# Half of the redirect puts behind the blocks, lookups in two alternating tiles, and the finish of a pair ahead of the dense relu

**Profile.** How to read it: one execution, slowest core, us unless ns; L and a number is a source line. 1 busy time by engine, 2 the same in 40 slices (tenths; PEclk the granted TensorE clock), 3 DMA queues, 4 the chain that set the end, 5 groups by cost and what they waited for, 6 DMA issues and landing times. The chain is left out here.

```text
span 2727.9 us, 62981 instructions
## 1 busy us (share of the span) xinstructions
PE 2546.7 (93%) x13172; PEld 2124.6 (78%) x13172; DVE 2372.0 (87%) x9130; ACT 2274.7 (83%) x8180; POOL 1640.4 (60%) x1718
## 2 busy tenths in 40 slices
PE   7999999999999999999999999999999698888886
PEld 6777777777888888888888888888888577777775
DVE  6989999998888888888888888899999799899896
ACT  6888888888888888888888888999999577777775
POOL 1035555547777777777777774454445267777775
PEclk9999999999999999999999999999999899999998
DMA  6677767677777777777777777777777566666663
GB/s 213 233 247 236 231 234 238 227 264 243 247 244 232 242 251 232 237 249 231 246 242 242 237 244 241 247 264 267 268 261 265 192 184 190 190 187 191 190 188 111
DMA packets 297254, 625.82 MB, mean 229 GB/s; under 512 B 65402, under 2 KB 170105, under 8 KB 297190
## 3 DMA queue, kind: packets, MB, share of 16 engines
q1 hardware_dynamic: 200832, 492.73, 53.2%
q0 software_dynamic: 65760, 104.47, 14.0%
q10 hardware_dynamic: 30598, 27.94, 3.1%
HBM read 340.08 MB, written 288.51 MB: 230 GB/s over the span
## 5 line engine op out<-in xcount | busy, mean ns | idle before, releaser
L760 PE MATMUL ps_z2b<-w2s_sb,hT 128*128 128x256 f32 x1560 | 376.3, 384 | 6.2 <-ACT hT L890 2.8
L760 PE MATMUL ps_z1a<-w1s_sb,xT_tile 128*128 128x256 f32 x1568 | 375.0, 382 | 3.4 <-DMA xT_tile<-xT 3.0
L665 POOL DMA_INDIRECT listing<-a_val,a_idx x224 | 218.1, 974 | 266.1 <-DVE a_idx L1262 204.5
L760 PE MATMUL ps_z2a<-w2s_sb,hT 128*128 128x256 f32 x1568 | 373.9, 381 | 4.1 <-ACT hT L890 2.5
L760 PE MATMUL ps_z1b<-w1s_sb,xT_tile 128*128 128x256 f32 x1560 | 372.0, 382 | 4.2 <-issue 3.5
L760 PEld LDWEIGHTS ps_z2b<-w2s_sb,hT 128*128 128x128 f32 x1560 | 289.0, 190 | 68.6 <-ACT hT L890 28.2
L760 PEld LDWEIGHTS ps_z2a<-w2s_sb,hT 128*128 128x128 f32 x1568 | 293.9, 190 | 58.6 <-ACT hT L890 17.0
L1207 DVE TENSOR_SCALAR o_tile<-o_tile,mv,rstd 128x256 f32<-128x256 f32 x782 | 303.3, 429 | 14.4
L760 PEld LDWEIGHTS ps_z1a<-w1s_sb,xT_tile 128*128 128x128 f32 x1568 | 283.6, 191 | 37.8 <-DMA xT_tile<-xT 3.7
L760 PEld LDWEIGHTS ps_z1b<-w1s_sb,xT_tile 128*128 128x128 f32 x1560 | 283.0, 191 | 36.5 <-issue 4.0
L1188 DVE BATCH_NORM_STATS2 stats<-o_tile 128x6 f32<-128x256 f32 x782 | 294.5, 419 | 13.4
(11 more groups left out here) (216 smaller groups left out, 6768.5 us busy)
## 6 DMA issues: line engine op xcount, KB each, us to landing
xT_tile<-xT SPq DMA_DIRECT2D x195, 512.0 KB, 5.1
x_tile<-x SPq DMA_DIRECT2D x195, 512.0 KB
h_all<-h_tile SPq DMA_DIRECT2D x195, 512.0 KB
out<-o_tile SPq DMA_DIRECT2D x195, 512.0 KB
self_x<-own ACTq DMA_DIRECT2D x201, 128.0 KB
h_all<-col_out SPq DMA_DIRECT2D x201, 128.0 KB
own<-h_all SPq DMA_DIRECT2D x201, 128.0 KB
x_own<-self_x SPq DMA_DIRECT2D x201, 128.0 KB
```

The costliest lines, as they stand in the source:

```text
L665: nc.gpsimd.indirect_dma_start(listed_at, bass.IndirectOffsetOnAxis(a_idx[n][:, q:q + 1], 0), a_val[n][:, q:q + 1], None, bounds_check=P * ...
L760: last = te.matmul(z[:, r, :], aT[:, r, h, :], w[:, h, :], start=False, stop=(r == 1 and h == H - 1), skip_group_check=seeded)
```

**Timings so far.**

| what | value |
|---|---|
| time, median of 3 | 2726.96 us (2726.0 to 2729.79) |
| the profiled execution | 2729.53 us, span 2727.9 us |
| mean granted TensorE clock | 0.992 of full |
| PE (TensorE) busy | 2546.7 us, 93% |
| DVE (VectorE) busy | 2372.0 us, 87% |
| ACT (ScalarE) busy | 2274.7 us, 83% |
| POOL (GpSimd) busy | 1640.4 us, 60% |
| DMA traffic | 625.82 MB, 229 GB/s |

**Reference program.**

```python
def _sage_conv(x, src, dst, Wl, bl, Wr, n):
    agg = segment_sum(x[src], dst, n)
    cnt = segment_sum(ones, dst, n)
    mean = agg / maximum(cnt, 1.0)[:, None]
    out = mean @ Wl.T + bl + x @ Wr.T
    return out / maximum(norm(out, axis=-1, keepdims=True), 1e-12)

h = relu(_sage_conv(x, src, dst, W1l, b1l, W1r, n))
h = _sage_conv(h, src, dst, W2l, b2l, W2r, n)
return layernorm(x + h)
```

**Change tried.** Of a block's eight puts, GpSimd issues those of columns 0 to 3 where it did; those of columns 4 to 7 are issued in a loop of their own, after the last block and ahead of the lookups, from the kept records, with the slot numbers worked out anew. Lookups use two sets of tiles: the requests of one block are issued before the answers of the block before it are kept. Both loops run over the number of blocks rounded up to pairs. In ScalarE's step, `finish` and `deviation` move ahead of the dense relu. The semaphores of the two bias loads are joined, and so are those of the ends and the keys.

```diff
-                    nc.gpsimd.indirect_dma_start(v["redirect"], bass.IndirectOffsetOnAxis(v["put_i"][:, q:q + 1], 0),
-                                                 v["slot_i"][:, q:q + 1], None,
-                                                 bounds_check=N - 1, oob_is_err=False).then_inc(r_put[q < HB], 16)
+                    if q < HB:
+                        nc.gpsimd.indirect_dma_start(v["redirect"], bass.IndirectOffsetOnAxis(v["put_i"][:, q:q + 1], 0),
+                                                     v["slot_i"][:, q:q + 1], None,
+                                                     bounds_check=N - 1, oob_is_err=False).then_inc(r_put, 16)
...
-            with pool.Fori(0, nb) as i:
-                nc.gpsimd.tensor_copy(r_idx[:], kept[:, bass.ds(i, 1), 0, :].rearrange("p o c -> p (o c)")).then_inc(r_asked, 1)
-                alone_wait(pool, r_asked, i + 1, v["mark"])
+            def put_late(i, par, round):
+
+                if not isinstance(i, int):
+                    alone_wait(pool, late_put_out[par], 16 * HB * round, v["mark"])
+                nc.gpsimd.tensor_copy(late_put[par][:], kept[:, block_of(i), 1, HB:CB].rearrange("p o c -> p (o c)"))
+                nc.gpsimd.tensor_scalar(late_slot[par][:], late_slot[par][:], float(2 * P * CB), None,
+                                        ALU.add).then_inc(late_made, 1)
+                alone_wait(pool, late_made, 3 + i, v["mark"])
+                for q in range(HB):
+                    nc.gpsimd.indirect_dma_start(v["redirect"], bass.IndirectOffsetOnAxis(late_put[par][:, q:q + 1], 0),
+                                                 late_slot[par][:, q:q + 1], None,
+                                                 bounds_check=N - 1, oob_is_err=False).then_inc(late_put_out[par], 16)
+
+            def get(i, par, moves):
+
+                nc.gpsimd.tensor_copy(r_idx[par][:], kept[:, block_of(i), 0, :].rearrange("p o c -> p (o c)")).then_inc(r_moved, 1)
+                alone_wait(pool, r_moved, moves, v["mark"])
                 for q in range(CB):
-                    nc.gpsimd.indirect_dma_start(r_got[:, q:q + 1], None, v["redirect"],
-                                                 bass.IndirectOffsetOnAxis(r_idx[:, q:q + 1], 0)).then_inc(r_found, 16)
-                pool.wait_ge(r_found, 16 * CB * i + 16 * CB)
-                nc.gpsimd.tensor_copy(v["hrow"][:, bass.ds(i, 1), :].rearrange("p o c -> p (o c)"), r_got[:]).then_inc(r_kept, 1)
-                pool.wait_ge(r_kept, i + 1)
+                    nc.gpsimd.indirect_dma_start(r_got[par][:, q:q + 1], None, v["redirect"],
+                                                 bass.IndirectOffsetOnAxis(r_idx[par][:, q:q + 1], 0)).then_inc(r_found[par], 16)
+
+            def keep(i, par, round, moves):
+
+                alone_wait(pool, r_found[par], 16 * CB * round + 16 * CB, v["mark"])
+                nc.gpsimd.tensor_copy(v["hrow"][:, block_of(i), :].rearrange("p o c -> p (o c)"), r_got[par][:]).then_inc(r_moved, 1)
+                alone_wait(pool, r_moved, moves, v["mark"])
...
+            with pool.If(pairs > 1):
+                with pool.Fori(1, pairs) as i:
+                    for par in range(2):
+                        put_late(2 * i + par, par, i)
+            for par in range(2):
+                alone_wait(pool, late_put_out[par], 16 * HB * pairs, v["mark"])
+            alone_wait(pool, r_put, 16 * HB * nb, v["mark"])
+            get(0, 0, 1)
+            get(1, 1, 2)
+            keep(0, 0, 0, 3)
+            with pool.If(pairs > 1):
+                with pool.Fori(1, pairs) as i:
+                    get(2 * i, 0, 4 * i)
+                    keep(2 * i - 1, 1, i - 1, 4 * i + 1)
+                    get(2 * i + 1, 1, 4 * i + 2)
+                    keep(2 * i, 0, i, 4 * i + 3)
+            keep(2 * pairs - 1, 1, pairs - 1, 4 * pairs)
...
                 delayed(act, i, k, 1, early, lambda: copy_hT(u))
+                for block, j in beside(FINISH, k, now, before):
+                    finish(block, j)
+                delayed(act, i, k, 3, early, lambda: deviation(i, k, (k + 1) % 2))
                 act.wait_ge(z1_normed, u + 1)
...
                 last.then_inc(h_made, 1)
-                for block, j in beside(FINISH, k, now, before):
-                    finish(block, j)
-                delayed(act, i, k, 3, early, lambda: deviation(i, k, (k + 1) % 2))
                 for block, j in beside(MULTIPLY, k, now, before):
```

More of the change, by code:

```diff
@@ L98, in build_gnn @@
         W = {n: sb(n, [P, H, D]) for n in ("w1l_sb", "w1r_sb", "w1s_sb", "w2l_sb", "w2r_sb", "w2s_sb")}
-        nb_i = sb("nb_i", [1, 8], I32)
+        nb_i = sb("nb_i", [1, 9], I32)
         order = sb("order", [P, (MAXB + 2) * CB])
@@ L376, in dense_and_first @@
     stats, mv, rstd = sb("stats", [P, 2, 6]), sb("mv", [P, 2, 2, 2]), sb("rstd", [P, 2])
-    r_idx, r_got = sb("r_idx", [P, CB], I32), sb("r_got", [P, CB], I32)
+    r_idx, r_got = ([sb(f"{n}{par}", [P, CB], I32) for par in range(2)] for n in ("r_idx", "r_got"))
+    late_put, late_slot = ([sb(f"{n}{par}", [P, HB], I32) for par in range(2)] for n in ("late_put", "late_slot"))
     ps_hT, ps_z1 = pb("ps_hT"), [pb("ps_z1a"), pb("ps_z1b")]
@@ L386, in dense_and_first @@
     bias1 = sb("bias1", [P, 2, D])
-    z1_seeded, bias1_in = sem("z1_seeded"), sem("bias1_in")
-    z2_free, bias2_in = sem("z2_free"), sem("bias2_in")
+    z1_seeded = sem("z1_seeded")
+    z2_free, biases_in = sem("z2_free"), sem("biases_in")
     z1_rooted, z1_step, z2_rooted, z2_step = map(sem, ("z1_rooted", "z1_step", "z2_rooted", "z2_step"))
@@ L393, in dense_and_first @@
         sem, ("ready", "e_made", "rec_got", "cur_made", "kept_made"))
-    r_put, indices = sems("r_put", 2), sems("indices", 2)
+    r_put, indices = sem("r_put"), sems("indices", 2)
     src, dst, recs, redirect = v["src"], v["dst"], v["recs"], v["redirect"]
@@ L400, in dense_and_first @@
     f_has, f_run, f_goes_on, l_has, l_dst = (edges[n] for n in ("f_has", "f_run", "f_goes_on", "l_has", "l_dst"))
+    nbi2 = sb("nbi2", [1, 1], I32)
     f_bases, base_of, f_sum = (edges[n] for n in ("f_bases", "base_of", "f_sum"))
@@ L423, in dense_and_first @@
     order_zeroed, listing_moved, below_made = map(sem, ("order_zeroed", "listing_moved", "below_made"))
-    a_made, ends_made, ends_got, bases_step = map(sem, ("a_made", "ends_made", "ends_got", "bases_step"))
+    a_made, ends_got, bases_step = map(sem, ("a_made", "ends_got", "bases_step"))
     scattered = sems("scattered_pass", PASSES)
     coming, coming_dst = sb("coming", [P, KEPT, CB]), sb("coming_dst", [P, CB])
-    r_asked, r_found, r_kept = sem("r_asked"), sem("r_found"), sem("r_kept")
+    r_moved, late_made = sem("r_moved"), sem("late_made")
+    r_found, late_put_out = sems("r_found", 2), sems("late_put_out", 2)
     s = v["col_sems"]
@@ L659, in _ @@
             listings = all_passes(pool)
+            pairs = pool.value_load(v["nb_i"][0:1, 8:9], min_val=0, max_val=(MAXB + 1) // 2 - 1) + 1
             alone_wait(pool, listing_moved, 16, v["mark"])
@@ L671, in _ @@
             alone_wait(pool, record_out, 16 * PARTS, v["mark"])
-            alone_wait(pool, ends_made, 1, v["mark"])
+            alone_wait(pool, e_made, 1, v["mark"])
             for n in range(2):
@@ L677, in gather_records @@
             def gather_records(i):
-                alone_wait(pool, e_made, i + 1, v["mark"])
+                alone_wait(pool, e_made, i + 2, v["mark"])
                 for q in range(CB):
@@ L721, in _ @@
             pool.wait_ge(f_put_out, 16)
-            pool.wait_ge(kept_made, nb + 1)
-            for half in range(2):
-                alone_wait(pool, r_put[half], 16 * HB * nb, v["mark"])
-            with pool.Fori(0, nb) as i:
-                nc.gpsimd.tensor_copy(r_idx[:], kept[:, bass.ds(i, 1), 0, :].rearrange("p o c -> p (o c)")).then_inc(r_asked, 1)
-                alone_wait(pool, r_asked, i + 1, v["mark"])
-                for q in range(CB):
-                    nc.gpsimd.indirect_dma_start(r_got[:, q:q + 1], None, v["redirect"],
-                                                 bass.IndirectOffsetOnAxis(r_idx[:, q:q + 1], 0)).then_inc(r_found, 16)
-                pool.wait_ge(r_found, 16 * CB * i + 16 * CB)
-                nc.gpsimd.tensor_copy(v["hrow"][:, bass.ds(i, 1), :].rearrange("p o c -> p (o c)"), r_got[:]).then_inc(r_kept, 1)
-                pool.wait_ge(r_kept, i + 1)
+            alone_wait(pool, kept_made, nb + 1, v["mark"])
@@ new lines, in block_of @@
+            def block_of(i):
+                return slice(i, i + 1) if isinstance(i, int) else bass.ds(i, 1)
+            def put_late(i, par, round):
[9 more added lines that the diff above has]
+                                                 bounds_check=N - 1, oob_is_err=False).then_inc(late_put_out[par], 16)
@@ new lines, in _ @@
+            for par in range(2):
```

(34 more changed lines are left out.)

**Estimate beforehand.** GpSimd's work behind the blocks was to bound the kernel: from 1719 us, late puts (179 + 5) and lookups (307 + 5) end about 2215, 92 us later; less 37 us slack, some 55 us are lost, giving 2782 us, range 2762 to 2798.

**After the run.** Run time went up by 2.0%.

The changed kernel took 2781.97 us (median of 4 runs, 2778.26 to 2787.16) against 2728.08 us: 1.0199 times, interval 1.0181 to 1.0218, or 53.9 us more. That it is slower is clear; whether by more than 2% is not, since the interval lies on both sides of 1.02. The profiled execution's span is 2785.5 us against 2727.9.

A forecast was written before the change was run, and what follows sets the result against it.

The forecast's parts named there:

- That TensorE and not GpSimd paces the blocks, so that four puts fewer hardly help: In the blocks: TensorE busy 584.79 of 600 us; taking four puts out frees 5.3 us of GpSimd per block, hardly moving dense work.
- That GpSimd had only 37 us to spare behind the blocks: Behind the blocks: lookups end at 2123.5 us, the second layer starts at 2162.46, leaving GpSimd about 37 us of slack.
- The late puts, forecast at 179 us and 5 us of landing: Behind the blocks: 26 blocks of four puts at 6.9 us a block, 179 us in all, and about 5 us of landing.
- The lookups, forecast at 307 + 5 us: Behind the late puts: 26 lookup blocks of 11.8 us each, 307 us, and 5 us for the last landing.
- That GpSimd's work begins at the same time as before: Behind the blocks: late puts and lookups counted from 1719 us, where the lookups began before, ending about 2215.
- ScalarE's order, "0 to 5 us either way": In ScalarE's step: 0.8 us of relu moves behind a pair's finish; TensorE's copies come after both, so 0 to 5 us either way.
- The 28 us that were named as the most: In the blocks: the order's effect is at most TensorE's whole idle, 15.2 of 600 us, or 28 us over 25 blocks.
- The start of the second layer behind the last lookup: Behind the lookups: they end 92 us later, 37 us of it slack, so the second layer starts some 55 us later.
- The path named as the strongest to a faster kernel: TensorE's idle all won, late puts taking half their charge and fitting the slack: about 2712 us; chance of faster 0.05.

**Why the prediction was right, and where it was not.**

The cause of the slowdown: GpSimd's work behind the blocks became the last thing that the second layer waits for. With the loop of late puts left out, the changed kernel took 2746.51 us instead of 2781.97, so 35.5 of the 53.9 us hang on it; with it left out, the second layer starts behind the dense rounds again and no longer behind GpSimd. What then remains is mainly the new order on ScalarE, which alone, put into the kernel before, took 2758.01 us against 2728.89. The two parts alone cost 29 us (the order) and 39 us (the changed kernel with the old order put back: 2768.02 us), together 54 and not 68: while GpSimd ends last, about half of the order's 29 us is hidden, and only what delays the blocks' end reaches GpSimd's chain.

- That TensorE and not GpSimd paces the blocks, so that four puts fewer hardly help: right. They gave 0.21 us a block with the old order on ScalarE and 0.30 with the new, 5 to 8 us over all, although each block freed about 5.3 us of GpSimd (estimated from 1.03 us for a put and 0.30 us of gap). GpSimd merely waited longer for TensorE and for its buffers. Part of the small gain can be VectorE's, which makes no indices any more for the puts taken out.
- That GpSimd had only 37 us to spare behind the blocks: right in size, it was 38.9 us from the last lookup kept to the second layer. Counting the 10.9 us that the second layer needs behind GpSimd's last instruction in the changed kernel, it was only 28.
- The late puts, forecast at 179 us and 5 us of landing: 170.0 us in all. From one late block's last put to the next one's first, with the two small operations, it took 1.4 us, where the sum had 1.8 without a row for it, and a late block took 6.3 us ((1905.3 - 1741.4) / 26), not 6.9.
- The lookups, forecast at 307 + 5 us: 301.0 us. The new lookups put into the kernel before, with nothing else changed, took 305 us instead of 404 and left the time at 2728.6 us: a gain of 100 us off the path. In the changed kernel, where GpSimd ends last, it is on the path; late puts with the old lookups were not run, but by these rows would have cost about 100 us more (an estimate).
- That GpSimd's work begins at the same time as before: wrong by 21.5 us, 15.3 of it the blocks' later end, 6.2 the way from there.
- ScalarE's order, "0 to 5 us either way", is the step that failed. It had been argued that the copies which TensorE needs come behind both pieces of work in either order. That holds, but it left out where ScalarE waits. VectorE's inverse norm comes late once a block; with the relu first, 0.84 us of relu fell into that wait, and with the finish first ScalarE stood idle for 1.90 us instead of 0.80 and did the relu afterwards, so that TensorE, waiting for the copies, idled 1.42 us instead of 0.93. The new order costs 0.77 to 0.86 us a block and about 7 us in the dense rounds behind, 29 us where the dense rounds end last. The 28 us that were named as the most are TensorE's idle in the blocks: they bound what an order can win there, not what it can cost. In the changed kernel only part of it shows: putting the old order back there gave 14 us (2768.02 us), by way of the blocks' end, from which GpSimd's chain starts.
- The start of the second layer behind the last lookup was taken as free. It took 10.9 us here and as much with the old order, against 6.5 to 6.8 us behind the last dense instruction where that ended last.

So the mechanism was right, GpSimd's work behind the blocks not fitting into its slack, but that the forecast of 2782 us met 2781.97 us so closely is luck, because errors offset each other: late puts and lookups came 25 us cheaper than summed (14 and 11), while the later beginning (21.5) and the end of the stage (10.9) cost 32 us that were not in the sum. With 2 us more slack than assumed, the second layer started 60.3 us later and not 55; it was itself 2.7 us shorter. The path named as the strongest to a faster kernel was also summed wrongly: all of TensorE's idle in the blocks won is 28 us, which gives about 2700 us and not 2712. None of it came: with the new order that idle grew, from 15.2 to 21.0 of 600 us.

**What to carry to other kernels.**

Work moved off a busy stretch has to fit into the slack of the stretch it lands in: ask of both stretches who ends last. Here TensorE paced the blocks, so relief for GpSimd bought little there, and in the kernel before the dense rounds ended last, so faster lookups alone bought nothing. Orders of independent work on one engine are not equal when one piece waits for another engine: put first what is ready, and let it fill the wait of the other. And measure each part of a combined change alone: here ScalarE's order cost 29 us, the late puts with the new lookups 39, the new lookups 0, and all together 54.

**What the runs showed of the hardware.**

- The first instructions of the late loop came 13.23 us after the put before them (12.44 us with the old order), where the kernels without late puts, which go straight to a lookup, waited 4.82 us (before), 2.54 (before with the new order), 2.52 (without late puts) and 1.61 (before with the new lookups) at that place. The trace shows no instruction in the surplus of about 8 to 12 us. The Trainium skill, "GPSIMD Engine Reference", section "Instruction dispatch", says that the first call to a freshly loaded kernel of GpSimd costs about 6 us more with no visible instruction. That is near, but no run isolated it here, and the cause stays open.
- Preparing an indirect transfer of 4 bytes per partition took about as long (0.95 us) as one of 1 KB (0.96 us): the small ones were no cheaper for GpSimd to prepare.
- The second layer, from its first memset to the end of the span, took 560.2 to 562.7 us in the three kernels with four puts in the blocks and 565.4 to 566.5 us in the three with eight. Its code was not changed, and why it differs was not found.
